# A Mamba stage: states transposed, scaled by C in ScalarE, and brought back by fp32 products

### Which function is being tuned?

```python
def _mamba(x, in_w, conv_w, conv_b, xp_w, dt_w, dt_b, A_log, D_skip, out_w):
    ...
    dbl = xc @ xp_w.T
    dt, Bm, Cm = jnp.split(dbl, [dtr, dtr + D_STATE], axis=-1)
    dt = jax.nn.softplus(dt @ dt_w.T + dt_b)
    A = -jnp.exp(A_log)
    def step(h, inp):
        dt_t, B_t, C_t, x_t = inp
        h = h * jnp.exp(dt_t[:, :, None] * A) + (dt_t * x_t)[:, :, None] * B_t[:, None, :]
        return (h, jnp.einsum('bds,bs->bd', h, C_t))
    _, ys = jax.lax.scan(step, h0, ...)
    y = ys.transpose(1, 0, 2) + xc * D_skip
    return y * jax.nn.silu(z) @ out_w.T
```

### What does the change do?

After the scan, each unit of states is cut into four quarters. TensorE transposes a quarter (four blocks of 128x128) into one of two staging banks of PSUM; time is then on the partitions, and ScalarE copies the quarter out with C as a scale per partition (`weighed`); TensorE brings each block back by an fp32 product with the identity, which sums into `y`. The multiply by C on VectorE and the spreading of C go. C is transposed once per row and scale (`ct`). The skip term goes into the same sum as a product with a diagonal matrix (`skip`) in place of a VectorE operation. The sum is gated into a tile of its own (`yg`). The projections go through the staging banks in pieces of 512 columns instead of through `work`, and the plan puts them at other units; ScalarE's table loads are partly written out after the Silu groups.

```diff
-                    dve.wait_ge(s_c, i + 1)
-                    dve.wait_ge(s_scan, i + 1)
-                    nc.vector.tensor_tensor(hb[:, r], hb[:, r], cps[:].unsqueeze(1).to_broadcast([P, DT2, UW]),
-                                            ALU.mult).then_inc(s_g, 1)
...
-                for d in tiles:
-                    ins = nc.vector.scalar_tensor_tensor(out=dtx[s][:, d, :], in0=xc[s][k][:, d, :], scalar=cols[:, 2, s, d:d + 1],
-                                                         in1=yps[:, d, 0:LEN[s]], op0=ALU.mult, op1=ALU.add)
...
+                nc.vector.tensor_tensor(out, yps[:, :, 0:LEN[s]], sz[s][:], ALU.mult).then_inc(s_post, 1)
...
+            def weigh(n, bank, u, i):
+
+                s, v = scale_of(u)
+                act.wait_ge(s_ready, n + 1)
+                for h, at, q, t in blocks(s, v, i):
+                    cut = slice(h * DI, (h + 1) * DI)
+                    ins = nc.scalar.activation(weighed[:, i, cut], stage[bank][:, cut], ACT.Copy,
+                                               scale=ct[s][:, t // P, q:q + 1])
+                ins.then_inc(s_taken, 1)
...
+                    for i in range(QUART if full else 0):
+                        if i == 2:
+                            if u + 1 < NU:
+                                decays(b, u + 1, not prev and u == 0)
+                            elif nxt:
+                                decays(b + 1, 0, False)
+                        weigh(n, bank, pu, i)
+                        n, bank = n + 1, 1 - bank
...
+            def turn(n, bank, u, i):
+
+                s, v = scale_of(u)
+                pe.wait_ge(s_taken, n - 1)
+                for h, at, q, t in blocks(s, v, i):
+                    for d in range(DT2):
+                        to = h * DI + d * P
+                        ins = nc.tensor.transpose(stage[bank][:, to:to + P], hb[:, u % 2, d, at:at + P], g.ident[:])
+                ins.then_inc(s_ready, 1)
+
+            def back(n, b, u, i, k, reused):
+
+                s, v = scale_of(u)
+                if v == 0 and i == 0:
+                    if reused:
+                        pe.wait_ge(s_post, b * 3 + s)
+                    for d in range(DT2):
+                        for c, wd in banks(LEN[s]):
+                            nc.tensor.matmul(yps[:, d, c:c + wd], skip[:, s, d, :], xc[s][k][:, d, c:c + wd], start=True,
+                                             stop=False)
+                pe.wait_ge(s_taken, n + 1)
+                for h, at, q, t in blocks(s, v, i):
+                    for d in range(DT2):
+                        ins = nc.tensor.matmul(yps[:, d, t:t + P], weighed[:, i, h * DI + d * P:h * DI + (d + 1) * P],
+                                               g.ident[:], start=False,
+                                               stop=(q == ST - 1 and (t + P) % min(HALF, LEN[s]) == 0))
+                if i == QUART - 1:
+                    ins.then_inc(s_y, 1)
...
+                    if full:
+                        pe.wait_ge(s_scan, b * NU + u)
+                        turn(n, bank, pu, 0)
+                        turn(n + 1, 1 - bank, pu, 1)
+                    if u + 1 < NU:
+                        pe.wait_ge(s_u, b * NU + (u + 1))
+                        spread(b, u + 1)
...
+                    if full:
+                        turn(n + 2, bank, pu, 2)
+                        back(n, pb, pu, 0, pk, reused)
+                        turn(n + 3, 1 - bank, pu, 3)
+                        back(n + 1, pb, pu, 1, pk, reused)
+                        lag = [(n + 2, pb, pu, 2, pk, reused), (n + 3, pb, pu, 3, pk, reused)]
+                        n = n + QUART
+                    for x, use in enumerate(at[u]):
+                        produce(n, bank, use, row_of(use, b), (1 - k) if use[:2] in NEXT_ROW or use[:2] in PREV_ROW else k,
+                                False)
+                        n, bank = n + 1, 1 - bank
+                        if lag:
+                            back(*lag.pop(0))
+                    for one in lag:
+                        back(*one)
```

The plan of the projections, before and after (`prep(s)` was the list of a scale's pieces; a piece of `xi` is a convolution of four taps):

```diff
-            for u, use in zip((1, 3, 4, 6, 7), prep(1)):
-                at[u].append(use)
-            for u, use in zip((8, 9, 11, 12), prep(2)):
-                at[u].append(use)
-                for u, use in zip((13, 14, 15, 16, 17, 18, 19, 21, 22, 24), FIRST):
-                    at[u].append(use)
...
+            at[2] += items("xi", 1) + items("xi", 2) + items("z", 1) + items("z", 2)
+            at[6] += items("xp", 1)
+            at[8] += items("ct", 1) + items("dt", 1)
+            at[10] += items("xp", 2)
+            at[11] += items("ct", 2) + items("dt", 2)
+            at[12] += items("z")
...
+                at[13] += items("turn")
+                at[14] += items("xi")
+                at[15] += items("xp")
+                at[16] += items("ct")
+                at[17] += items("dt", 0, (0, 1))
+                at[21] += items("dt", 0, (2, 3))
```

More of the change, by code:

```diff
@@ L1420, in mamba_phase @@
         NU = sum(UNITS)
+        PIECES = [DT2 * t // HALF for t in LEN]
         conv_w = sb("conv_w", [P, SCALES, TAPS, DI])
@@ L1461, in mamba_phase @@
         work = ps("work", [P, UW])
-        cps = ps("c", [P, UW])
+        stage = [ps(f"stage{k}", [P, HALF]) for k in range(2)]
         yps = ps("y", [P, DT2, UW])
@@ L1501, in mamba_phase, with items @@
         block = ctx.enter_context(nc.Block())
[L1503 to L1507, removed]
+        FOLDS = SCALES + SCALES * DT2 + 2
+        def items(kind, s=0, js=None):
+            if js is None:
+                js = range({"turn": 2, "fuse": 2, "ct": 1, "xp": -(-LEN[s] // HALF),
+                            "out": -(-LEN[s] // HALF)}.get(kind, PIECES[s]))
+            return [(kind, s, j) for j in js]
+        START = (items("turn") + items("xi") + items("xp") + items("ct") + items("dt"))
         def plan(prev, nxt):
@@ L1538, in batches, with blocks, unit_before @@
         def batches(main, eng):
-            main(0, 0, len(FIRST), plan(False, True), False, True)
+            odd = len(START) + N_FIRST
+            main(0, 0, len(START), len(START) % 2, FIRST, False, True)
             with eng.Fori(0, (BATCH - 2) // 2) as i:
[L1542 to L1552, removed]
+                main(i * 2 + 1, 1, use_base(i * 2 + 1), odd % 2, FULL, True, True)
+                main(i * 2 + 2, 0, use_base(i * 2 + 2), (odd + N_FULL) % 2, FULL, True, True)
+            main(LAST, LAST % 2, use_base(LAST), (odd + N_FULL * (LAST - 1)) % 2, FINAL, True, False)
         def piece(s, j):
             at = j * HALF
[L1557 to L1563, removed]
+            wd = min(HALF, LEN[s])
+            return [(c, (at + c) // LEN[s], (at + c) % LEN[s], wd) for c in range(0, HALF, wd)]
+        def blocks(s, v, i):
+            out = []
+            for h in range(2):
+                at = (2 * i + h) * P
+                out.append((h, at, v * NS[s] + at // LEN[s], at % LEN[s]))
+            return out
+        def unit_before(b, u):
+            return (b, u - 1) if u else (b - 1, NU - 1)
         split_no = lambda b, s: b * 3 + (s + 1)
@@ L1709, in finish, with main @@
                 nc.gpsimd.tensor_tensor(hl[:, k], hl[:, k], hh[:], ALU.add).then_inc(s_h3, 1)
-            def main(b, k, base, at, prev, nxt):
+            def main(b, k, base, odd, at, prev, nxt):
                 for u in range(NU):
[L1713 to L1716, removed]
+                    for use in at[u]:
+                        kind, s, j = use
+                        row = row_of(use, b)
+                        if use == ("out", 2, 0):
+                            interpolate(b - 1, 2, not prev)
+                        elif use == ("out", 1, 0):
                             interpolate(b, 1, not prev)
-                        elif use[0] == "fuse":
+                        elif use == ("fuse", 0, 1):
                             rstd(b - 1)
[L1720 to L1724, removed]
+                        elif kind == "xp" and j == -(-LEN[s] // HALF) - 1:
+                            split(row, s, s > 0 and not prev)
+                        elif kind == "dt" and (j % 2 or s == 2):
+                            softplus(row, s, j // 2 if s == 0 else 0, 1 - k if s == 0 else k, s > 0 and not prev)
+                    if u == 7 and prev:
                         finish(b - 1, 1 - k)
@@ new lines, in consume @@
+            def consume(n, bank, use, b, kr, first):
+                kind, s, j = use
+                src = stage[bank]
+                if kind in ("xi", "z") and j == 0 and not first:
+                    act.wait_ge(s_post, (b - 2) * 3 + 1 if (kind, s) == ("xi", 0) else (b - 1) * 3 + (s + 1))
+                elif kind == "xp" and j == 0 and not (first and s == 0):
+                    act.wait_ge(s_split, split_no(b, s) - 1)
+                elif kind == "dt" and (j % 2 == 0) and not (first and (s, j) == (0, 0)):
```

(89 more changed lines are left out.)

395 lines of the change are left out of this document (166 added, 229 removed).

### What did one profiled run look like?

How to read it: one execution, slowest core, us unless ns; L and a number is a source line. 1 busy time by engine, 2 the same in 40 slices (tenths; PEclk the granted TensorE clock), 3 DMA queues, 4 the chain that set the end, 5 groups by cost and what they waited for, 6 DMA issues and landing times. The chain is left out here.

```text
span 11602.9 us, 109722 instructions
## 1 busy us (share of the span) xinstructions
PE 8842.1 (76%) x35105; PEld 4559.2 (39%) x35105; DVE 7011.9 (60%) x8170; ACT 4374.9 (38%) x5655; POOL 4613.6 (40%) x2514
## 2 busy tenths in 40 slices
PE   5578888888999931766676766666766759999999
PEld 4422222222376620333333333333333326666666
DVE  2266666666322122999999999999999972222222
ACT  1124444444411201444444444444444423333333
POOL 7601100111143045577676777777777730000000
PEclk6579999999866965888888888888888879999999
DMA  2221122222000221000000000000000000000000
GB/s 87 59 34 31 24 34 31 34 34 34 10 18 15 68 70 57 0 4 4 4 4 4 4 4 4 4 4 4 4 1 4 4 21 8 9 7 9 7 9 8
DMA packets 211102, 225.40 MB, mean 19 GB/s; under 512 B 29193, under 2 KB 163505, under 8 KB 210248
## 3 DMA queue, kind: packets, MB, share of 16 engines
q1 hardware_dynamic: 182008, 169.50, 6.9%
q0 software_dynamic: 28672, 50.72, 1.5%
HBM read 139.32 MB, written 88.87 MB: 20 GB/s over the span
## 5 line engine op out<-in xcount | busy, mean ns | idle before, releaser
L1914 DVE TENSOR_TENSOR_SCAN m_hb<-m_da,m_hb 128x2048 f32<-128x2048 f32 x448 | 2137.8, 4772 | 52.2 <-DVE m_hb L1906 3.4
L2021 PE MATMUL m_y<-m_hb,g_ident 128*128 128x512 f32 (+1 forms) x4096 | 2020.2, 634 | 37.4 <-DVE m_dtx L1857 33.3
L656 DVE TENSOR_REDUCE a_tops<-a_work 128x1 f32<-128x512 f32 x2048 | 1279.6, 684 | 435.5 <-PE a_work L743 420.4
L593 ACT ACTIVATE a_pt<-a_score 128x1024 f32<-128x1024 f32 x1024 | 1036.6, 1023 | 1330.7 <-PE a_score L770 1327.8
L1810 ACT ACTIVATE m_da<-m_dt,m_decay 128x1023 f32<-128x1023 f32 (+2 forms) x1536 | 1096.3, 781 | 910.3 <-DVE m_hb L1914 574.6
L2021 PEld LDWEIGHTS m_y<-m_hb,g_ident 128*128 128x128 f32 x4096 | 912.7, 227 | 834.4 <-issue 682.2
L2248 DVE SCALAR_TENSOR_TENSOR t_h<-t_down,t_comb,t_h 128x128 f32<-128x128 f32 x1024 | 288.4, 345 | 1573.1 <-PE t_down L2304 1573.1
L1906 DVE TENSOR_TENSOR m_hb<-m_work,m_dtx 128x2048 f32<-128x2048 f32 x448 | 1023.3, 2284 | 307.6 <-PE m_work L2009 168.2
L1919 DVE TENSOR_TENSOR m_hb<-m_hb,m_c 128x2048 f32<-128x2048 f32 x448 | 1025.1, 2288 | 46.7
L2009 PE MATMUL m_c<-m_bc,m_pick 128*128 128x512 bf16 (+1 forms) x1024 | 328.7, 422 | 936.3 <-DVE m_hb L1919 936.2
L2294 PE MATMUL t_up<-t_xt,t_up_w 128*128 128x512 f32 x2048 | 971.8, 619 | 69.4 <-ACT t_hid L2179 69.4
(11 more groups left out here) (283 smaller groups left out, 12461.9 us busy)
## 6 DMA issues: line engine op xcount, KB each, us to landing
part_rows<-a_parts SPq DMA_DIRECT2D x32, 768.0 KB, 3.7
a_qs<-part_rows SPq DMA_DIRECT2D x96, 256.0 KB, 8.8
a_ks<-part_rows SPq DMA_DIRECT2D x96, 256.0 KB, 8.9
slots_x<-e_zeros SPq DMA_DIRECT2D x20, 512.0 KB, 4.8
x_rows<-slots_x SPq DMA_DIRECT2D x16, 640.0 KB
slots_y<-x_outs SPq DMA_DIRECT2D x16, 640.0 KB, 4.5
first_layer_out<-g_h SPq DMA_DIRECT2D x16, 512.0 KB, 3.3
m_hl<-first_layer_out SPq DMA_DIRECT2D x16, 512.0 KB, 4.0
```

The costliest lines, as they stand in the source:

```text
L593: nc.scalar.activation(pt[:, s % RING, :], score[s % 2][:], ACT.Exp, scale=HD ** -0.5).then_inc(s_exp, 1)
L656: ins = nc.vector.tensor_reduce(tops[:, c, col:col + 1], work[:, cols], AX_X, ALU.max)
L1914: nc.vector.tensor_tensor_scan(every, da[:, r].rearrange("p d c -> p (d c)"), every, 0.0, ALU.mult, ALU.add).then_inc(s_scan, 1)
L2021: ins = nc.tensor.matmul(yps[:, d, c:c + wd], g.ident[:], hb[:, u % 2, d, at:at + wd], start=(v == 0 and m == 0), stop=(v == UNITS[s] - 1 ...
```

### How long did it take before?

| | before |
|---|---|
| time, median of 3 runs | 11603.24 us |
| the profiled execution | 11604.7 us |
| its span in the trace | 11602.9 us |
| TensorE busy (matmuls) | 8842.1 us, 76% |
| VectorE busy | 7011.9 us, 60% |
| GpSimd busy | 4613.6 us, 40% |
| ScalarE busy | 4374.9 us, 38% |

### What happened to the run time?

Change in run time: +2.7%.

The changed kernel takes 11924.08 us (median of 4 runs, 11919.74 to 11925.24) against 11605.4 us of the kernel before beside it: a ratio of 1.0274, 95% interval 1.0256 to 1.0292, or 319 us slower.

What follows compares the result with a forecast made beforehand. All four engines would come near 8 us per unit with TensorE the bound; with short waits and lumpy projections 9.1 us instead of 10.8, 448 x 1.7 = 760 us less: 10850 us, 8 times in 10 between 10550 and 11180.

Steps and rivals of the forecast that it cites:

- VectorE would fall from 10.0 to about 7.6 us per unit: Mamba stage: VectorE loses the product with C and the skip addition, so 10.0 us per unit becomes about 7.6.
- TensorE would go from 7.5 to 8.3 to 8.7 us per unit: Mamba stage: TensorE loses C's spreading and the old sum, gains transposes (2.0 to 2.4 us) and fp32 products (3.7 us).
- ScalarE's copies would stay under 0.42 us each: Eight scaled copies of 128x256 per unit join ScalarE's 4.9 us; at 0.42 us each they would reach TensorE's level.
- GpSimd keeps 7.5 us: Mamba stage: GpSimd's busy time per unit stays at 7.5 us.
- I expect 9.1 us per unit: Mamba stage: a unit falls from 10.8 to 9.1 us, 448 x 1.7 = 760 us less.
- short waits: Handover through two staging banks, and ScalarE's decays between second and third quarter, add short waits; no separate size given.
- the projections come in lumps: Mamba stage: projections now come in lumps, some longer than the one unit VectorE can run ahead; no separate size given.
- The mechanism that the prediction named for slower: Quarters run one after another, over 10 us plus 1.8 of projections: 11.8 us per unit, near 12050 us; slower's chance 0.07.

### Why was the prediction wrong?

The main cause of the 319 us: the change made TensorE and ScalarE links in the chain of every unit and left TensorE little free time in the units that have nothing else in them, so what they do or wait for beside the states, which the old kernel hid wholly or in part while VectorE worked, now adds to the time. With three of four convolution taps left out, 284 to 290 us of TensorE's time, the old kernel gained 43 us and the changed one 287 us; with GpSimd's softplus cut short (nine of its eleven steps on 8 columns), the old one gained 282 us and the changed one 506 us. With both cut the changed kernel took 11124 us and the old one 11279: the gain in the units themselves is there, and these two costs eat it and more. In VectorE's own account, its busy time fell by 1118 us (7011.9 to 5893.4), and its waits grew by more: ahead of the product with B from 307.6 to 1455.2 us, and ahead of the three gates of a row, which multiply a scale's finished sum, from 7.8 to 400.9 us.

- That VectorE would fall from 10.0 to about 7.6 us per unit was right: 650 us busy in 1,000 at 11.5 us per unit is 7.5. In a plain unit, one with no projection or gate beside it, VectorE now runs without a gap, 6.64 us for 9.14.
- That TensorE would go from 7.5 to 8.3 to 8.7 us per unit was nearly right: 771 in 1,000 is 8.9. The products took 1974.8 / 448 = 4.4 us instead of 3.7, the transposes 1127 / 448 = 2.5 instead of 2.0 to 2.4.
- That ScalarE's copies would stay under 0.42 us each was right: 1415.3 us for 3584 is 0.39. ScalarE didn't come near 8 us for all that, but to 590 in 1,000, or 6.8 us: its table loads fell from some 470 to 95 of 1.28 us each, which the forecast left out. That GpSimd keeps 7.5 us was right as well: 661 in 1,000 is 7.6.
- The step that failed was the one from these sums to a time: "I expect 9.1 us per unit", all four engines near 8 us, plus "short waits", which leaves 0.4 to 0.8 us above TensorE's 8.3 to 8.7. It was 11.5, and TensorE stood idle for 2.6 of them. A sum of busy times per unit bounds a unit only if the work of one unit can fill the gaps of another. Here it hardly can. In one plain unit TensorE was busy 6.53 of 6.64 us, where it had been busy 6.18 of 9.14. And by the program the two staging banks are taken in a fixed order by two engines that work in order, and VectorE may be one unit ahead and no more, so free time in a plain unit can't be saved up for a convolution or a projection that comes later. That the banks and buffers do this is read from the program; no run had more of them.
- That the projections come in lumps which one unit of slack doesn't swallow was the right place but the wrong reason, and it was sized as a small wait. With the projection pieces spread over more units the kernel took 11902.5 us instead of 11924.1: it isn't the lump that costs. Nor was it TensorE's volume in every unit: products in bf16 took 1199 us off TensorE's busy time in those products and brought 189 us.
- GpSimd was counted by its busy time, and the waits for it weren't looked at. In the old kernel ScalarE waited 478 us for GpSimd's softplus (326.5 ahead of the decays, 151.8 at the dt pieces, the projections that feed the softplus), but the decays are made a unit ahead, and VectorE's waits put down to GpSimd were 139.4 us, 100.6 of them in one. In the changed kernel ScalarE waits 585 us, not much more, but the copies of the states stand behind that wait in the same queue, and TensorE and VectorE wait with it. Cutting the softplus short took 360 us off VectorE's waits ahead of the product with B there, and 99 us in the old kernel. Shorter units should make this worse (not tested), since GpSimd's 44 us for a softplus of 1024 columns (7122.4 to 7166.3 us in the trace after the change) have to fit beside fewer microseconds of the others.
- The mechanism that the prediction named for slower, the four quarters one after the other in every unit, isn't what happened: plain units are the ones that gained. Where the quarters' length does show is at the gates, which the forecast left out: VectorE needs the last quarter of a scale there, and waits 400.9 us in all for it instead of 7.8.

Left open: the softplus (506.4 - 281.5 = 225 us) and three taps (287 - 43 = 244 us) together cost the changed kernel 469 us more than the old one, against the 319 us that it lost. How the other projections (z, xp, dt, out), the fourth tap and the gates share in what is left of the gain in the plain units (28 x 2.5 us x 16 rows = 1120 us) wasn't cut apart in any run. The waits at the gates alone were still 404.4 us with the softplus cut short and three taps left out.

### What carries over to other kernels?

Before work is moved from the busiest engine to one that is 70% busy, ask what its other 30% hide: work that filled its waits is nearly free there (43 us of 284 here), and is paid in full once the engine has a place in the chain of every step (287 of 290). Where in-order engines pass buffers round, look for each piece between two handovers that waits for a third engine; everything behind it waits too. Look as well for whoever needs the last result of a step that the change makes longer, as the gates do here (7.8 us of waiting before, 400.9 after). A sum of busy times is a lower bound, and how near a kernel comes to it depends on how far the engines can run ahead of each other; that last was not varied here.

### What did the runs show of the hardware?

GpSimd's operations on two tiles of 1024 fp32 columns mostly took either some 2.3 us or some 6.2 us. In one stretch of the changed kernel a scan of VectorE began at 7152.66 us, just after a GpSimd operation of 2.34 us (7152.53), and took 6.50 us instead of 4.42; the GpSimd operation that began during it, at 7155.05, took 6.23 us and ended at 7161.28, 2.1 us after the scan (7159.16). While one ran the other stood. The Trainium skill says so on the page "SBUF — State Buffer", section "Who interferes with whom": a VectorE instruction with two inputs in SBUF contends with a GpSimd instruction that reads SBUF, and the one that comes second is blocked. The trace agrees. The scan reads two tiles in SBUF; the product with B, which reads one of its inputs from PSUM, kept its 2.26 to 2.29 us.

A long wait of TensorE costs it speed as well. Three windows of the changed kernel, during a stretch in which TensorE waited 9.19 us for a staging bank that ScalarE held, at the end of it and after it (length, then the busy us of TensorE, its weight loads, VectorE, ScalarE and GpSimd; the granted clock is third from the end):

```profile
7156.00:7167.00 11.00, 2.56 (x9) 1.78 (x8) 3.15 (x1) 0.57 (x1) 9.96 (x3) 0.50 0.00 0
7167.00:7171.00 4.00, 2.86 (x9) 1.71 (x10) 0.00 (x0) 3.94 (x7) 0.00 (x0) 0.50 0.02 4
7171.00:7186.00 15.00, 11.28 (x90) 10.59 (x91) 12.10 (x4) 11.67 (x30) 14.20 (x4) 0.96 0.00 0
```

The clock is at its lower level (0.50 of 2.4 GHz) while TensorE is nearly idle and through its first eight transposes, which took 2.27 us in all; in the stretch after it is 0.96, and eight take 1.04 us (at 7177.59). With the products in bf16 TensorE had less to do, 648 us in 1,000 instead of 771, and the granted clock from 6000 to 7000 us fell from 0.91 to 0.78, while its unchanged transposes rose from 1127.0 to 1328.5 us: part of what the cheaper products saved went back that way. The page "TensorE: Matmul & The Clock Gate" of the Trainium skill, section "What's actually happening", has the two levels and says that recent work sets which of them is granted, which agrees with these rows.
